# Value steps in blocks of 4, 6 and 6 per unit, eight exponential buffers and two gelu stages

**Profiler page.** How to read it: one execution, slowest core, us unless ns; L and a number is a source line. 1 busy time by engine, 2 the same in 40 slices (tenths; PEclk the granted TensorE clock), 3 DMA queues, 4 the chain that set the end, 5 groups by cost and what they waited for, 6 DMA issues and landing times.

```text
span 3815.9 us, 61895 instructions; the slowest of 8 cores (3802.2 to 3815.9 us)
## 1 busy us (share of the span) xinstructions
PE 3761.0 (99%) x21506; PEld 1503.4 (39%) x21506; DVE 2797.8 (73%) x1912; ACT 2691.6 (71%) x2671; POOL 183.2 (5%) x359
## 2 busy tenths in 40 slices
PE   7999999999999999999999999999999999999999
PEld 3444444433333333333333333333333333333334
DVE  6352111178888888878888898888888988888882
ACT  2321111178888888788888887888888878888880
POOL 0000000000000000000000000000000000000000
PEclk9999999999999999999999999999999999999999
DMA  9666344379999856486666566766665556666654
GB/s 204 129 142 129 82 110 99 70 140 153 152 157 154 151 127 212 147 156 127 129 127 128 131 200 181 129 132 129 128 127 134 185 180 129 126 131 125 133 120 168
DMA packets 179771, 535.25 MB, mean 140 GB/s; under 512 B 32496, under 2 KB 81648, under 8 KB 138128
## 3 DMA queue, kind: packets, MB, share of 16 engines
q0 software_dynamic: 46848, 354.57, 48.8%
q1 hardware_dynamic: 132624, 176.73, 16.2%
HBM read 757.73 MB, written 71.30 MB: 217 GB/s over the span
## 4 chain that ended last, share of the span: by engine, by line
PE 93%; DVE 2%; DMA 2%; issue 1%; ACT 1%; DVEq 0%; ACTq 0%; SPq 0%; POOLq 0%
PE psF L1103 48%; PE psV L1188 12%; PE pM L1260 12%; PE psM L1171 8%; PE ppj L1224 6%; PE psF L1113 5%; DVE acc L1552 1%; PE psF L1130 1%; PE psF L1142 1%; DMA xt<-x 1%; ACT e L1371 0%; DMA wb<-wvm 0%; DVE accb L1556 0%; DMA wb<-w_b 0%; DMA wb<-h_b 0%
## 5 line engine op out<-in xcount | busy, mean ns | idle before, releaser
L1552 DVE TENSOR_TENSOR acc<-acc,e 128x2048 f32<-128x2048 f32 x832 | 1904.8, 2289 | 126.6 <-ACT e L1376 71.6
L1371 ACT ACTIVATE e<-psM,biasb 128x1536 bf16<-128x1536 f32 x1024 | 1576.0, 1539 | 401.9 <-PE psL L1171 216.7
L1103 PE MATMUL psF<-xn_own,wb 128*128 128x512 bf16 x4096 | 972.4, 380 | 2.8 <-DMA wb<-h_b 2.8
L1103 PE MATMUL psF<-bufX,wb 128*128 128x512 bf16 x4096 | 968.5, 380 | 0.0
L1103 PEld LDWEIGHTS psF<-bufX,wb 128*128 128x128 bf16 x4096 | 363.6, 98 | 487.6 <-issue 115.1
L1103 PEld LDWEIGHTS psF<-xn_own,wb 128*128 128x128 bf16 x4096 | 362.1, 98 | 491.1 <-issue 122.3
L1188 PE MATMUL psV<-e,vb 128*64 128x512 bf16 x4096 | 492.3, 383 | 0.0
L1260 PE MATMUL pM<-xn_own,wb 128*128 128x512 bf16 x2048 | 442.3, 379 | 1.6 <-DVE stg L1464 1.1
L1171 PE MATMUL psM<-qb,kb 32*128 32x512 bf16 x3072 | 400.6, 385 | 11.8 <-ACT e L1371 9.4
L1376 ACT ACTIVATE e<-psR,biasb 128x512 bf16<-128x512 f32 x512 | 347.9, 680 | 0.1
L1376 ACT ACTIVATE e<-psL,biasb 128x512 bf16<-128x512 f32 x512 | 347.6, 679 | 0.1
(11 more groups left out here) (110 smaller groups left out, 2078.0 us busy)
## 6 DMA issues: line engine op xcount, KB each, us to landing
wb<-h2m POOLq DMA_DIRECT2D x128, 1024.0 KB, 8.6
wb<-h1m POOLq DMA_DIRECT2D x98, 1024.0 KB, 9.2
kb<-k_scr SPq DMA_DIRECT2D x128, 256.0 KB, 4.9
vb<-v_scr SPq DMA_DIRECT2D x128, 256.0 KB, 5.5
wb<-w_b POOLq DMA_DIRECT2D x32, 1024.0 KB, 6.3
wb<-h_b POOLq DMA_DIRECT2D x30, 1024.0 KB, 8.4
xt<-x SPq DMA_DIRECT2D x32, 512.0 KB, 6.1
wb<-w12m POOLq DMA_DIRECT2D x16, 1024.0 KB, 9.3
```

Source lines behind the costliest of these rows:

```text
L1103: t = pe.matmul(pf, wbuf[slot][:, 128 * n:128 * (n + 1)], src_of(kind, c)[:, 512 * n:512 * (n + 1)], start=(n == 0), stop=(n == 31))
L1371: act.activation(eb[i % NE][:, 0:1536], psM, AF.Exp, bias=biasb[:, h:h + 1]).then_inc(s_exp, 1)
L1552: dve.tensor_add(acc, acc, ee).then_inc(s_add, 1)
```

**Starting point.**

- time, median of 3: 3815.69 us (3814.69 to 3820.44)
- the profiled execution, its own time: 3817.48 us
- its span on the slowest core: 3815.9 us (cores: 3802.2 to 3815.9)
- granted TensorE clock, all cores: 0.998 to 0.999
- busy: TensorE, VectorE, ScalarE: 99%, 73%, 71%
- chain that ended last: share of TensorE: 93%
- 700 to 1400 us: TensorE, VectorE, ScalarE busy: 697.70, 539.88, 547.05 us
- 2100 to 2800 us: TensorE, VectorE, ScalarE busy: 696.63, 604.86, 599.35 us
- a weight transfer of 1 MB (`wb<-h2m`), issue to landing: 8.6 us

**Reference program.**

```python
xn = layernorm(x)                                  # x: (4, 4096, 1024)
q, k = heads of xn @ Wq.T * D**-0.5, xn @ Wk.T     # 2*16 heads of D = 32
v = xn @ Wv.T                                      # 16 heads of 64
aw = softmax(q @ k.T)                              # per head pair: two maps
aw = aw[:, :, 0] - lam * aw[:, :, 1]
attn = rmsnorm(aw @ v) * g * (1 - LAMBDA_INIT)
h = silu((xn @ w1.T) * s1) * ((xn @ w2.T) * s2)    # 1024 -> 4096
h = gelu((h @ h1.T) * t1)                          # 4096 -> 4096
h = gelu((h @ h2.T) * t2)                          # 4096 -> 4096
out = x + attn @ Wo.T + (h @ w3.T) * s3            # 4096 -> 1024
```

**Patch.** The value blocks of a unit become steps 0 to 3, 4 to 9 and 10 to 15. A block may start when the last exponential of its last step is done; behind a score step it starts at once, as before. In other places it started when the next exponential was at least NE - 1 = 5 steps beyond the block's first step; now it starts when the next exponential is more than two steps beyond the block's last step. There are eight exponential buffers and two gelu stages. Two assumed costs of the planner are changed too, that of an add and that of a weight transfer.

```diff
-C_ADD = 2.29
+C_ADD = 2.32
...
-C_W = 8.5
-
-NE, NWB, AVB = 6, 5, 4
+C_W = 7.0
+
+NE, NWB = 8, 5
+BLOCKS = (4, 6, 6)
+BLOCK_FROM = tuple(sum(BLOCKS[:k]) for k in range(len(BLOCKS)))
+BLOCK_LAST = tuple(a + n - 1 for a, n in zip(BLOCK_FROM, BLOCKS) for _ in range(n))
...
-                blk_end = v - v % AVB + AVB - 1
+                blk_end = v - v % pu + BLOCK_LAST[v % pu]
...
-            if mode == COLS and v_ok and v % AVB:
+            if mode == COLS and v_ok and v % pu not in BLOCK_FROM:
                 return ("V", v), COLS, 2 * C_MM
...
-            if v_ok and nxt["X3"] - v >= NE - 1:
+            if v_ok and nxt["X3"] > blk_end + 2:
                 return ("V", v), COLS, 2 * C_MM
...
-                    y = self._at(("G", q - 3)) if q >= 3 else 0.0
+                    y = self._at(("G", q - 2)) if q >= 2 else 0.0
...
-    gst = [S3(f"gst{i}", [128, GELU_BATCH * 512], F32) for i in range(3)]
+    gst = [S3(f"gst{i}", [128, GELU_BATCH * 512], F32) for i in range(2)]
...
-        act.activation(dst_of(kind, c)[:, 2048 * q:2048 * (q + 1)], gst[k % 3], AF.Gelu).then_inc(
+        act.activation(dst_of(kind, c)[:, 2048 * q:2048 * (q + 1)], gst[k % 2], AF.Gelu).then_inc(
...
-        if a % GELU_BATCH == 0 and m >= 3:
-            dve.wait_ge(s_gelu, m - 2)
+        if a % GELU_BATCH == 0 and m >= 2:
+            dve.wait_ge(s_gelu, m - 1)
...
-        dve.tensor_scalar(gst[m % 3][:, o:o + 512], pf, ssc[:, a:a + 1], None, OP.mult).then_inc(
+        dve.tensor_scalar(gst[m % 2][:, o:o + 512], pf, ssc[:, a:a + 1], None, OP.mult).then_inc(
```

**Effect.** Change in run time: -0.82%.

The changed kernel takes 3785.23 us (median of 4, 3782.72 to 3787.01) against 3815.35 us before: 30.1 us less, a ratio of 0.9918 with a 95% interval of 0.9901 to 0.9935. The direction was right; the size was not, since 3799 us was forecast and the range began at 3786 us.

A forecast was written before the change was run, and what follows sets the result against it. TensorE was taken to bound the kernel. Of about 31 us of switches at value blocks 8 us would remain, a gain of up to 23 us, taken as 17 us: 3799 us, range 3786 to 3814 us.

The forecast's parts named there:

- That TensorE bounds the stretch and that only changes of form and waits could move: TensorE between 700 and 3790 us: it hardly waits, matmuls stay the same, only switches of array form and waits can change.
- A switch at 0.11 to 0.12 us, and one per block before, 256 blocks: TensorE before: nearly every value block adds one switch between array forms, 256 blocks, about 31 us in all.
- A block of six reaches the next scores and adds no change, one of four adds one, 23 us in all: Value blocks after: sixes lead straight into scores, 64 fours still add one switch; 8 of 31 us left, gain up to 23.
- Blocks held up at a unit's start, and periods where the scores are paced, give some back; I take 17 us: Discount on the value-block gain: held-up blocks and paced scores lower it from up to 23 us to 17 us.
- Only the values were counted: Switches on TensorE: the gain of up to 23 us was summed from those around value blocks.
- The waits: TensorE's waits for exponentials and weights: longest before 9.4 and 3.7 us; no change in them entered the 17 us gain.
- its slower case: TensorE waits for exponentials and weights grow by 30 us, giving about 3829 us; chance 0.08 for slower by over 0.2%.
- The exponentials lose nothing, as the end has room: Scores: a block delays them 0.66 us twice a unit, before 0.34 us four times; last scores start at 3719 us.
- The sum: Whole kernel: 31 us of switches less 8 us left, up to 23 us, cut to 17 us, giving 3799 us.

**Why the kernel became faster, and by more than forecast.**

**The main cause.** TensorE is the limit of this kernel (99% busy before and after), and it pays 0.105 to 0.124 us each time it goes between whole-array matmuls, scores in row strips and values or sums in column strips. The change cut these changes from 2421 to 2178; read from the starts of all matmuls on six cores, they take 241.3 us in place of 267.9, which is 26.6 of the 31.8 us that the stretch from the first scores to the last matmul lost. Waits fell by 3.8 us in the mean, which is less sure, as they differ by core (22 to 25 us before, 13 to 27 us after). The changes of form are shown in both directions: with the deeper buffers and the planner costs, but blocks of four and the old rule, the kernel took 3817.6 us, as before; with one feed-forward matmul put inside each block of six, all else as in the changed kernel, it took 3820.8 us, 35.6 us more than the changed kernel, of which 27.5 are changes of form and 8.1 are waits.

The Trainium skill, page "TensorEngine Tiling (Array Packing)", section "Key Properties", says that changing the tiling mode, not just the tile, drains TensorE. The traces agree on where the time lies: from the last pair of values to the sums, both in two column strips, it is 0.216 us from start to start, as within a block, so that step costs nothing, while a block that goes on to scores, to row strips, takes 0.124 us more than its pairs.

**That TensorE bounds the stretch and that only changes of form and waits could move**: right. The matmuls are the same 21506 and take 2740.9 us of the stretch in every kernel.

**A switch at 0.11 to 0.12 us, and one per block before, 256 blocks**: right. The order of before had 267 changes around its blocks: 209 blocks stood between whole-array work and scores, 36 the other way round, and eleven stood inside whole-array work and cost two.

**A block of six reaches the next scores and adds no change, one of four adds one, 23 us in all**: right to within its accuracy. 122 of 128 blocks of six stood between two score steps, or between scores and sums, and 71 changes are left around values, against 64 expected. That is 196 fewer, at the mean of 0.11 us some 21 us. Blocks of four in the same place behind scores gave 6 us in all (3809.7 us): they end 2.17 us after the scores began, and scores followed each other no closer than 2.30 us in any of the kernels, so feed-forward came between.

**"Blocks held up at a unit's start, and periods where the scores are paced, give some back; I take 17 us"**: this step failed. No such loss is in the order, beyond seven changes, below 1 us. A discount of 6 us was taken from the sum without a row that showed it.

**Only the values were counted**: the other step that failed. The matmuls of the softmax sums use column strips too. They had 111 changes and have 60, as 32 of the 64 now stand right behind the last value block of a unit; 51 fewer, 5 to 6 us. With the sums put one feed-forward matmul away from the values in 31 units, the kernel took 3798.8 us, 13.6 us more: 6.3 us of changes and 7.3 us of waits, about half of which this edit brings. The timeline that was read for the forecast showed a sum between feed-forward matmuls, 0.12 and 0.10 us lost at its two sides.

**The waits**: the forecast took them as unchanged or, in its slower case, up by 30 us because a weight transfer is now planned at 7.0 us and took 8.6. Weights did land no sooner (9.5 us at the median, 8.6 before), and one wait for them is new, 3.0 to 5.8 us once on each core, but other waits shrank. The waits are 20.6 us after and 24.4 before in the mean. They depend on the order in detail: the five other orders measured have means of 27.9 to 30.0 us. With the two planner costs put back and the blocks kept, the kernel took 3794.8 us in two runs, 9.6 us more: the waits rose by 9.4 us, the changes of form fell by 1.7 us, and the last 2 us are not accounted for. With the new costs and deeper buffers but blocks of four, nothing was gained. So some 10 us of the result hang on the planner costs in this one order. How a cost leads to fewer waits was not followed, nor which of the two it is. That the waits fell at all was not foreseen and is luck as far as the forecast goes.

**The exponentials lose nothing, as the end has room**: right for the time. From the first scores to the last it is now 2949.4 us, 4 us more than before (2945.3 us), but matmuls of other kinds are still left behind the last scores, 56.5 us of them where it was 92.4 us; the gain is there.

**The sum**: 21 us at the values, 5 to 6 us at the sums and 4 us of waits make 30 to 31 us, against 17 forecast; the forecast's own full 23 us would have given 3792 us, 7 us above the measured time, and the 5 to 6 us of the sums are most of that, as the values gave 21 us and not 23. With waits as in the five other orders, 7 to 9 us longer, the time would have been some 3793 us (an estimate), inside the range; the two failed steps would still be there.

**What to carry to other kernels.**

Where an engine is busy all the time and pays for a change of form, count the changes over the whole order, for every kind of work that uses each form, and multiply by the price read from start to start: here 243 changes at 0.11 us told 27 of 30 us. A run of work saves its changes on both sides only if it is long enough to meet the next piece that cannot be moved; four value steps ended at least 0.13 us ahead of the next possible scores, six reached them. A discount in a sum needs a row as much as a gain does.

**What the runs showed of the hardware.**

- A change between whole array, row strips and column strips costs 0.105 to 0.111 us on leaving whole-array matmuls or scores and 0.124 us on leaving values or sums. Of the 0.124 us, 0.024 lie at the start: the first pair in column strips takes 0.240 us to the next, where later pairs take 0.216 us. From the last pair of values to the sums it is 0.216 us too, so going on from values to sums within column strips costs nothing, and values and sums together cost what one change does. These are medians, the same to 0.002 us in all kernels wherever a kind is frequent.
- Taking one matmul of 0.216 us from a full piece of nine ahead of scores saves only 0.07 to 0.08 us: scores then follow each other after 2.30 us in place of 2.37, behind an exponential that takes 1.54 us, and the rest becomes a wait. The busy share does not show it; the distance between starts does (1.97 us for eight matmuls and the step, where nine take 2.05).
- Orders that run the same matmuls with the same buffers differ by up to 9 us in their mean waits: 20.6 us after (13 to 27 us by core), 30.0 us with the planner costs of before (28 to 32 us by core).
